# The experts' down projection from operands split into a high and a low part, in a vision-transformer tower with eight experts

## What was changed

Each `w3` block and each `hid` block is split into a high and a low part. The moving operand holds `hid`'s high part in columns 0 to 184 and its low part in columns 185 to 369. Per block and half, one f32r product of `w3_hi` with all 370 columns and one of `w3_lo` with the first 186 columns take the place of the f32 product; columns 0 to 184 of a bank then hold hi\*hi + lo\*hi, columns 185 to 369 hold hi\*lo. (The 186th column adds `w3_lo` times the first column of the low part to the low half.) Once an expert, ACT copies the second half out (`take_y_lo`) and DVE adds the first half to it (`sum_y`). The splits are an ACT copy and a DVE subtraction each; `w3` is split in four parts of 512 elements per partition, for the next expert at fc = 2, 3, 5, 7, and for expert 0 ahead of its first step.

```diff
-        hid = sb("hid", [P, 4, NS])
+        hid = sb("hid", [P, 2, NS])
+        hid_split = sb("hid_split", [P, 4, 2 * NS], F32R)
+        w3_hi = [sb(f"w3_hi{b}", [P, FC, D], F32R) for b in range(2)]
+        w3_lo = [sb(f"w3_lo{b}", [P, FC, D], F32R) for b in range(2)]
+        y_lo = sb("y_lo", [P, KD, NS])
...
-                sp.wait_ge(down_done, FC * (e - 1))
+                sp.wait_ge(w3_lo_done, W3_PARTS * (e - 1))
                 sp.dma_start(w3[e % 2][:, :, :], w3T[e]).then_inc(w3_in[e % 2], 16)
...
             def down(e, fc):
-                pe.wait_ge(hid_done, step + 1)
+                pe.wait_ge(hid_lo_done, step + 1)
                 if fc == 0:
-                    pe.wait_ge(w3_in[e % 2], 16 * (e // 2) + 16)
+                    pe.wait_ge(w3_lo_done, W3_PARTS * (e + 1))
...
-                    mm = pe.matmul(bank[YT_BANK[k]][:, 0:NS], w3[e % 2][:, fc, k * P:(k + 1) * P], hid[:, step % 4, :],
-                                   start=(fc == 0), stop=(fc == FC - 1))
+                    o, rows = bank[YT_BANK[k]][:, 0:2 * NS], slice(k * P, (k + 1) * P)
+                    pe.matmul(o, w3_hi[e % 2][:, fc, rows], hid_split[:, step % 4, :], start=(fc == 0), stop=False, skip_group_check=True)
+                    mm = pe.matmul(o[:, 0:NS + 1], w3_lo[e % 2][:, fc, rows], hid_split[:, step % 4, 0:NS + 1], start=False,
+                                   stop=(fc == FC - 1), skip_group_check=True)
...
                     gate_up(e, fc)
-                    if fc >= 2:
+                    if e >= 1 and fc < 2:
+                        down(e - 1, FC - 2 + fc)
+                    if fc == 3:
+                        down(e, 0)
+                        down(e, 1)
+                    if fc >= 4:
                         down(e, fc - 2)
-                    elif e >= 1:
-                        down(e - 1, FC - 2 + fc)
-                    if e >= 1 and fc == 2:
+                    if e >= 1 and fc == 3:
                         turn_y(e - 1)
...
+            def hid_hi(e, fc):
+                act.wait_ge(hid_done, step + 1)
+                act.activation(hid_split[:, step % 4, 0:NS], hid[:, step % 2, :], ACT.Copy).then_inc(hid_hi_done, 1)
+            def split_w3(e, n):
+                act.activation(w3_hi[e % 2][:, chunk, :], w3[e % 2][:, chunk, :], ACT.Copy).then_inc(w3_hi_done, 1)
+            def take_y_lo(e):
+                for k in range(KD):
+                    act.activation(y_lo[:, k, :], bank[YT_BANK[k]][:, NS:2 * NS], ACT.Copy).then_inc(y_lo_done, 1)
...
+            for n in range(W3_PARTS):
+                split_w3(0, n)
             act.wait_ge(xT_in_psum, 1)
...
                     if e == 0 and fc == 4:
                         weigh()
                     if e >= 1 and fc == 1:
-                        take_yT(e - 1)
-                    if e >= 1 and fc == 3:
+                        take_y_lo(e - 1)
+                    hid_hi(e, fc)
+                    if e >= 1 and fc == 4:
                         outputs(e - 1)
+                    if e + 1 < EXPERTS and fc in (2, 3, 5, 7):
+                        split_w3(e + 1, (2, 3, 5, 7).index(fc))
                     if e + 1 < EXPERTS and fc == 6:
                         take_tokens(e + 1)
...
                     hidden(e, fc)
+                    if e >= 1 and fc == 1:
+                        sum_y(e - 1)
+                    hid_lo(e, fc)
+                    if e + 1 < EXPERTS and fc in (2, 3, 5, 7):
+                        rest_w3(e + 1, (2, 3, 5, 7).index(fc))
                     if e == 0 and fc == 3:
                         slots_before()
                     if e == 0 and fc == 5:
                         slots_after()
...
-            dve.tensor_copy(yT[:, 1, :], bank[YT_BANK[1]][:, 0:NS]).then_inc(last_yT_done, 1)
+            sum_y(e)
```

More of the change, by code:

```diff
@@ L41 @@
 STEPS = EXPERTS * FC
+W3_PARTS = 4
 EPS = 1e-5
@@ L249, in vit_tower @@
         last_half = sem("last_half")
-        last_yT_done = sem("last_yT_done")
+        hid_hi_done = sem("hid_hi_done")
+        hid_lo_done = sem("hid_lo_done")
+        w3_hi_done = sem("w3_hi_done")
+        w3_lo_done = sem("w3_lo_done")
+        y_lo_done = sem("y_lo_done")
         yT_done = sem("yT_done")
@@ L644, in turn_last_y @@
                 e = EXPERTS - 1
-                pe.wait_ge(yT_done, KD * e + 1)
-                pe.wait_ge(last_yT_done, 1)
+                pe.wait_ge(yT_done, KD * EXPERTS)
                 pe.wait_ge(yw_done[1], e)
@@ L834, in silu @@
                 act.activation(sg[:, step % 2, :], bank[GU_BANK[step % len(GU_BANK)]][:, 0:NS], ACT.Silu).then_inc(silu_done, 1)
-            def take_yT(e):
-                act.wait_ge(down_done, FC * (e + 1))
+            def hid_hi(e, fc):
+                step = FC * e + fc
+                act.wait_ge(hid_done, step + 1)
+                if step >= 4:
+                    act.wait_ge(down_done, step - 3)
+                act.activation(hid_split[:, step % 4, 0:NS], hid[:, step % 2, :], ACT.Copy).then_inc(hid_hi_done, 1)
+            def split_w3(e, n):
+                chunk = slice(n * FC // W3_PARTS, (n + 1) * FC // W3_PARTS)
+                if n == 0:
+                    act.wait_ge(w3_in[e % 2], 16 * (e // 2) + 16)
+                    if e >= 2:
+                        act.wait_ge(down_done, FC * (e - 1))
+                act.activation(w3_hi[e % 2][:, chunk, :], w3[e % 2][:, chunk, :], ACT.Copy).then_inc(w3_hi_done, 1)
+            def take_y_lo(e):
+                if e == EXPERTS - 1:
+                    act.wait_ge(last_half, 1)
+                else:
+                    act.wait_ge(down_done, FC * (e + 1))
                 if e >= 1:
-                    act.wait_ge(y_in_psum, e)
+                    act.wait_ge(yT_done, KD * e)
                 for k in range(KD):
-                    act.activation(yT[:, k, :], bank[YT_BANK[k]][:, 0:NS], ACT.Copy).then_inc(yT_done, 1)
+                    if k == KD - 1:
+                        act.wait_ge(down_done, FC * (e + 1))
+                    act.activation(y_lo[:, k, :], bank[YT_BANK[k]][:, NS:2 * NS], ACT.Copy).then_inc(y_lo_done, 1)
             def outputs(e):
@@ L855, in outputs @@
                                    scale=w_slot[0:n, e, s:s + 1]).then_inc(yw_done[s], 1)
-            act.activation(unused[:, :], area_row[:, :], ACT.Silu)
+            act.activation(unused[:, 0:KD], gamma_t[0:1, :], ACT.Silu)
             act.wait_ge(rows_sent, 16 * 2 * GROUPS)
@@ L875, in _ @@
             e = EXPERTS - 1
-            act.wait_ge(last_half, 1)
-            act.wait_ge(y_in_psum, e)
-            act.activation(yT[:, 0, :], bank[YT_BANK[0]][:, 0:NS], ACT.Copy).then_inc(yT_done, 1)
+            take_y_lo(e)
             act.wait_ge(y_in_psum, e + 1)
@@ L1110, in _, with rest_w3, sum_y @@
                         memory_part(n, *WIDE[n])
+            def rest_w3(e, n):
+                chunk = slice(n * FC // W3_PARTS, (n + 1) * FC // W3_PARTS)
+                dve.wait_ge(w3_hi_done, W3_PARTS * e + n + 1)
+                dve.tensor_tensor(w3_lo[e % 2][:, chunk, :], w3[e % 2][:, chunk, :], w3_hi[e % 2][:, chunk, :].bitcast(F32),
+                                  ALU.subtract).then_inc(w3_lo_done, 1)
+            def sum_y(e):
+                if e >= 1:
+                    dve.wait_ge(y_in_psum, e)
+                for k in range(KD):
+                    dve.wait_ge(y_lo_done, KD * e + k + 1)
+                    dve.tensor_tensor(yT[:, k, :], bank[YT_BANK[k]][:, 0:NS], y_lo[:, k, :], ALU.add).then_inc(yT_done, 1)
             for b in range(2):
@@ L1115, in _ @@
             clear_ins.then_inc(slots_cleared, 1)
+            for n in range(W3_PARTS):
+                rest_w3(0, n)
             dve.wait_ge(xT_in_psum, 2)
@@ L1138, in hidden, with hid_lo @@
                 dve.wait_ge(silu_done, step + 1)
-                if step >= 4:
-                    dve.wait_ge(down_done, step - 3)
-                dve.tensor_tensor(hid[:, step % 4, :], bank[GU_BANK[step % len(GU_BANK)]][:, NS:2 * NS], sg[:, step % 2, :],
+                dve.tensor_tensor(hid[:, step % 2, :], bank[GU_BANK[step % len(GU_BANK)]][:, NS:2 * NS], sg[:, step % 2, :],
                                   ALU.mult).then_inc(hid_done, 1)
+            def hid_lo(e, fc):
+                step = FC * e + fc
+                dve.wait_ge(hid_hi_done, step + 1)
+                dve.tensor_tensor(hid_split[:, step % 4, NS:2 * NS], hid[:, step % 2, :], hid_split[:, step % 4, 0:NS].bitcast(F32),
+                                  ALU.subtract).then_inc(hid_lo_done, 1)
             for e in range(EXPERTS):
@@ L1152, in _ @@
             e, n = EXPERTS - 1, TILE_SLOTS[1]
-            dve.wait_ge(down_done, STEPS)
-            dve.wait_ge(y_in_psum, e)
-            dve.tensor_copy(yT[:, 1, :], bank[YT_BANK[1]][:, 0:NS]).then_inc(last_yT_done, 1)
+            sum_y(e)
             dve.wait_ge(y_in_psum, e + 2)
```

## The computation

```
xb = buf[:E * C].reshape(E, C, D)                # 8 experts, 185 slots, 256 channels
gu = jnp.einsum('ecd,efd->ecf', xb, w12)         # gate and up projection, 2 x 1024 features
g, u = jnp.split(gu, 2, axis=-1)
h = jax.nn.silu(g) * u
yb = jnp.einsum('ecf,edf->ecd', h, w3)           # down projection, 1024 -> 256
```

## Baseline

| | us |
|---|---|
| median of 3 runs | 230.68 (230.31 to 230.92) |
| the profiled execution | 232.26 |
| its span in the trace (first to last instruction) | 230.4 |
| PE busy, of the span | 211.0 (92%) |
| DVE busy | 85.5 (37%) |
| ACT busy | 75.9 (33%) |
| POOL busy | 45.8 (20%) |

### One profiled run, no edit

The page is one execution under the profiler, slowest core; times in us unless marked ns, Lnnn a source line. Parts: engine busy times, 40 slices in busy tenths (PEclk is TensorE's granted clock), DMA queues, the critical chain, the costliest instruction groups (busy, mean ns, idle before and its releaser), DMA issues.

```text
span 230.4 us, 3652 instructions
## 1 busy us (share of the span) xinstructions
PE 211.0 (92%) x1349; PEld 188.3 (82%) x1349; DVE 85.5 (37%) x289; ACT 75.9 (33%) x223; POOL 45.8 (20%) x46
## 2 busy tenths in 40 slices
PE   0996989999999797999999999999999999999960
PEld 0686988767757545999999999999999999999960
DVE  7668976769867710132112111111111111111120
ACT  3435153677421500253313322222232222232310
POOL 3012300000165640000050040220220400500504
PEclk9999999999999978899999999999999999999996
DMA  6774998542023227750670860960931923200301
GB/s 226 225 238 120 293 344 291 213 193 77 23 70 98 76 60 192 231 239 0 239 312 0 311 249 3 364 215 11 410 138 46 434 87 104 91 0 0 36 1 18
DMA packets 10762, 36.17 MB, mean 157 GB/s; under 512 B 3406, under 2 KB 6816, under 8 KB 8568
## 3 DMA queue, kind: packets, MB, share of 16 engines
q1 hardware_dynamic: 7894, 32.88, 39.7%
q0 software_dynamic: 2336, 2.13, 4.9%
q10 hardware_dynamic: 514, 0.92, 1.2%
HBM read 31.42 MB, written 5.35 MB: 160 GB/s over the span
## 4 chain that ended last, share of the span: by engine, by line
PE 79%; DVE 7%; DMA 4%; POOL 3%; issue 3%; ACT 1%; POOLq 1%; ACTq 0%
PE bank L614 36%; PE bank L626 17%; PE bank L596 3%; PE bank L519 2%; DMA wp_sb<-in 2%; PE bank L506 2%; PE bank L392 2%; POOL token_rows L1178 2%; PE bank L475 1%; DVE x_lo L913 1%; PE bank L639 1%; PE bank L461 1%; PE bank L487 1%; DMA rows_in<-token_rows 1%; PE bank L435 1%
## 5 line engine op out<-in xcount | busy, mean ns | idle before, releaser
L614 PE MATMUL bank<-xb,w 128*128 128x185 f32 x512 | 93.1, 326 | 0.7 <-DVE xb L1117 0.7
L614 PEld LDWEIGHTS bank<-xb,w 128*128 128x128 f32 x512 | 83.5, 193 | 1.2 <-issue 0.8
L1141 DVE TENSOR_TENSOR hid<-bank,sg 128x185 f32<-128x185 f32 x64 | 22.4, 351 | 107.6 <-ACT sg L834 107.6
L834 ACT ACTIVATE sg<-bank 128x185 f32<-128x185 f32 x64 | 20.9, 327 | 91.2 <-PE bank L614 91.2
L626 PE MATMUL bank<-hid,w 128*128 128x185 f32 x256 | 50.2, 319 | 0.0
L1195 POOL DMA_INDIRECT out<-yw,slot_token x16 | 23.9, 1495 | 119.8 <-ACT yw L854 110.5
L626 PEld LDWEIGHTS bank<-hid,w 128*128 128x128 f32 x256 | 42.1, 189 | 0.0
L1178 POOL DMA_INDIRECT token_rows<-rowbuf,dest x12 | 11.6, 965 | 6.2 <-DVE dest L1086 3.2
L356 PE MATMUL bank<-wp_hi,x_hi 128*111 128x256 f32 x36 | 11.5, 320 | 0.5 <-DVE x_lo L913 0.5
L357 PE MATMUL bank<-wp_lo,x_hi 128*111 128x256 f32 x36 | 10.6, 296 | 0.0
L358 PE MATMUL bank<-wp_hi,x_lo 128*111 128x256 f32 x36 | 10.6, 295 | 0.0
(11 more groups left out here) (150 smaller groups left out, 250.8 us busy)
## 6 DMA issues: line engine op xcount, KB each, us to landing
w<-in SPq DMA_DIRECT2D x8, 2048.0 KB, 10.2
w<-in SPq DMA_DIRECT2D x8, 1024.0 KB, 4.9
x_flat<-in SPq DMA_DIRECT2D x6, 333.0 KB, 5.5
token_rows<-rows_in SPq DMA_DIRECT2D x1, 1728.0 KB
rows_in<-token_rows SPq DMA_DIRECT2D x8, 144.0 KB
wp_sb<-in ACTq DMA_DIRECT2D x2, 384.0 KB, 5.2
out<-h SPq DMA_DIRECT2D x5, 111.0 KB
w_sb<-in SPq DMA_DIRECT2D x2, 256.0 KB, 5.9
```

The costliest lines, as they stand in the source:

```text
L614: mm = pe.matmul(o, w[:, part, k, :], xb[b][:, k, :], start=(k == 0), stop=(k == KD - 1))
L834: act.activation(sg[:, step % 2, :], bank[GU_BANK[step % len(GU_BANK)]][:, 0:NS], ACT.Silu).then_inc(silu_done, 1)
L1141: dve.tensor_tensor(hid[:, step % 4, :], bank[GU_BANK[step % len(GU_BANK)]][:, NS:2 * NS], sg[:, step % 2, :], ALU.mult).then_inc(hid_done, 1)
```

## Timing with the edit

Run time went down by 0.74%.

228.84 us (median of 14 executions; before, on the same chips, 230.60): ratio 0.9926, 95% interval 0.9902 to 0.9951; two disturbed executions, at 235.9 and 238.1, are left out of the ratio, as are two of experiment 7 (232.15 and 233.83) and one of experiment 9 (232.07) of theirs. The forecast was 229.0, from 226.0 to 234.8. The profiled execution took 228.57 us, its span is 226.6.

What follows compares the result with a forecast made beforehand. From 90 us on PE's records were taken to bound the kernel, ACT and DVE being cover; 232.26 - 4.2 + 1.4 + 0.1 + 1.05 = 230.6 us profiled, a median of 229.0, range 226.0 to 234.8.

Steps and rivals of the forecast that it cites:

- Products (4.2 us): In down: 128 pairs at 0.171 + 0.110 = 0.281 us replace f32 products of 0.314, saving 4.2 us.
- a distance of 0.11 behind the narrow record: Sign in down's PE timeline that the forecast is right: pairs start 0.28 us apart, the narrow record's slot 0.11.
- columns alone: Rival in experiments 1 and 2: down's products cost by columns only, plain steps of 1.71 and 1.77 us; no chance given.
- Narrow products at f32's price or half of it: Two rivals, each pair's second product: 0.314 us, 253 us total, chance 0.16; or 0.157, 234.4 us, chance 0.09.
- No floor by weights: Rival, narrow product in down: it costs 0.086 us by columns, 226.2 us total, chance 0.07.
- Expert 0 (1.4 us): Ahead of step 8: table loads, split and slots_after delay the next xb, so PE stalls 1.4 us, once.
- The cover of 0.16 us ahead of each `xb`: From gate_up(e, 6) to the next expert's xb: 2.22 us against PE's 2.38, so 0.16 us of cover is left.
- The prices of the new operations: On ACT and DVE: 0.35 us per 185-column copy or subtraction, 0.63 and 0.68 per part of w3.
- Tail (1.05 us): Last gate_up to last transposes: 3.39 us instead of 2.54, with a 0.69 us wait for hid_lo; costs 1.05 us.
- Start (0.1 us): Before the first gate_up: DVE's rests of w3 free it at about 89.4 instead of 89.29 for xb, 0.1 us.
- The bound of 0.5, given for another reason: At the start: if the splits do not overlap at all, DVE is free 0.4 us later, costing 0.5 us.
- The gain eaten: Rival: later xb waits at six expert boundaries, or PE's clock falling at expert 0's stall, give 230.7 us; chance 0.18.

Runs made afterwards that it cites:

- experiment 7: The change's kernel with slots_after and the third w3 part later, DVE's first xb half before the w3 rests, last block in f32: 226.89 us, ratio 0.9818.
- experiment 9: The kernel of experiment 7 plus one f32 filling product of 512 columns between turn_x(0) and the first gate_up: 226.43 us, ratio 0.9808.
- experiment 2: The change's kernel with the wide product cut into two f32r products of 186 columns, each with its own weight load: 234.55 us.
- experiment 1: The change's kernel with the second product of each pair cut from 186 columns to 64: 229.73 us, with the clock fallen at the start.
- experiment 3: The change's kernel with slots_after of expert 0 moved on DVE from behind hid_lo(5) to behind hid_lo(6): 227.58 us.
- experiment 4: The change's kernel with the last expert's last block in the f32 product, without hid_hi and hid_lo: 229.59 us, with the clock fallen at the start.

## Review

### Why the prediction was right

- **Products (4.2 us).** The mechanism was right and the sum a little small: 64 steps at 0.071 are 4.5. Both terms were extrapolated, 0.171 from 334 columns and 0.110 from f32 weight loads; experiment 2 shows the 0.110 for float32r weights too. What it said would show in the trace was wrong: it looked for a distance of 0.11 behind the narrow record, and got 0.09; the wait lies in the wide record behind it. Read alone, the distances would have spoken for "columns alone" with a dearer wide product; experiments 1 and 2 rule that out.
- **Narrow products at f32's price or half of it.** Fell: three products of 186 columns cost 0.11 each, neither 0.157 nor 0.314, and 64 columns instead of 186 changed nothing.
- **No floor by weights.** Fell too, by experiments 1 and 2. The rule of the Trainium skill (page "TensorE: Matmul & The Clock Gate", section on weight-path perf modes) gives weights a faster load where there are 128 of them and their type is not FP32. Float32r weights did not get it here: with 128 columns of them each record of 186 columns behind the first held PE for 0.11, as the f32 transposes do.
- **Expert 0 (1.4 us).** 1.43 by the starts (the page's idle time is 1.26), and over the path named: taking slots_after out of it left 0.57 (0.40), moving the third `w3` part too left nothing.
- **The cover of 0.16 us ahead of each `xb`** held at all six later experts. The prices of the new operations were right within 0.02, which it needed.
- **Tail (1.05 us).** 3.39 us forecast, 3.39 measured, the wait of PE 0.49 ahead of the record and 0.70 ahead of its weight load, against 0.69.
- **Start (0.1 us).** Too small. From the first transposes to the first gate_up it took 2.10 us (89.77 - 87.67), against 1.63 before (89.90 less 88.27, where the trace of before has its first transposes): 0.47. The step that failed held the rests of `w3` against the absolute time of DVE's `xb` in one execution. The rows came 0.6 us earlier this time, and ACT's last DMA issue, behind which the splits start, only 0.33 (85.05, 85.38 before), so DVE's rests stood in front of its `xb`. In the traces of experiments 1, 3 and 4, which leave the start as it is, the same stretch took 1.94, 2.13 and 1.81: 0.2 to 0.5 is what it costs, by when the rows come. With the rests behind `xb` (experiment 7) it is 1.64. The bound of 0.5, given for another reason, took it in.
- **The gain eaten.** Neither the later `xb` nor a clock that falls at step 8 was seen.

The sum of the parts from the trace, 1.9 us from first gate_up to last transposes less 0.47 at the start, is 1.4; the medians give 1.76, the forecast was 1.65. The two profiled executions cannot settle 0.3 us. That the total came so close is in part luck: the products gave 0.3 more than forecast and the start took 0.4 more.

### What to carry to other kernels

Price an f32r product by the larger of two terms, its columns and the load of the next weights; where columns are few, put two operands side by side before the same weights, since a second load costs as much as the first. When work on side engines doubles, add up the chain from one bound instruction to the next and not the busy shares: 11 us an expert were free here, and 0.95 us of bookkeeping at the wrong place on DVE cost 0.9. A buffer's release belongs to its last reader: when a split takes over from a product as the reader, the load's wait has to move with it.

### What was not expected of the hardware

- Where the wait for weights shows: in experiment 1 a record of 64 columns is followed after 0.03 us, and the next wide record takes 0.25, where behind a record of 186 columns it takes 0.19 to 0.20. Distances of single records mislead; only the sum over a pair or a step prices it.
- The clock at the start falls in some executions and not in others of the same kernel: in the profile of experiment 4, the granted clock is 0.50, the level of 1.2 GHz, from 91 to 93 behind a stretch from 87.2 to 89.7 with four transposes and two waits; in that of the change it is 1.00 behind such a stretch. The first four gate_ups, up to the first down, then take 6.65 us (89.73 to 96.38) instead of 4.98 (89.77 to 94.75), 1.7 more. That is as large as the change, so two single profiles of these kernels can differ by it either way.
